# Two-layer compressed interaction network: the order of loads and weight splits ahead of the first block

**Trace summary.** One profiled execution on the slowest core, in us unless ns is written; L12 is line 12 of the kernel. 1 busy time (PEld: TensorE's weight loads), 2 busy tenths in 40 slices (PEclk: granted clock), 3 DMA queues, 4 the chain that ended last, 5 costly groups with the idle time before them and its releaser, 6 DMA issues.

```text
span 1061.5 us, 15669 instructions
## 1 busy us (share of the span) xinstructions
PE 1018.5 (96%) x3904; PEld 735.5 (69%) x3904; DVE 889.7 (84%) x531; ACT 836.6 (79%) x2644; POOL 947.0 (89%) x290
## 2 busy tenths in 40 slices
PE   4399999999999999999999999999999999999998
PEld 1166777767777677776777777776777777777775
DVE  4578898879889789888889789887988988988986
ACT  1468888878888789787888788887888888878875
POOL 2479999989999899998999999998999999998842
PEclk8699999999999999999999999999999999999999
DMA  7857756758476486846749566575857747674430
GB/s 203 238 147 226 187 166 177 192 150 228 140 202 191 114 223 178 206 135 183 202 131 242 166 166 184 167 193 155 213 149 199 201 131 206 179 194 127 116 85 10
DMA packets 94329, 183.16 MB, mean 173 GB/s; under 512 B 11704, under 2 KB 13048, under 8 KB 94136
## 3 DMA queue, kind: packets, MB, share of 16 engines
q1 hardware_dynamic: 93480, 181.48, 62.5%
q10 hardware_dynamic: 784, 1.05, 0.4%
HBM read 98.17 MB, written 0.39 MB: 93 GB/s over the span
## 4 chain that ended last, share of the span: by engine, by line
PE 83%; issue 5%; ACT 3%; SPq 3%; POOL 2%; DMA 2%; DVE 1%; ACTq 0%; POOLq 0%; DVEq 0%
PE y L552 19%; PE y L566 18%; PE y L526 10%; PE y L573 10%; PE y L559 10%; PE y L529 5%; PE y L579 5%; PE xb L539 5%; PE y L501 1%; ACT y1r L365 1%; DMA za<-w_far 1%; POOL al L294 1%; ACT unused L357 1%; DMA rot<-x_rows 1%; SPq L175 1%
## 5 line engine op out<-in xcount | busy, mean ns | idle before, releaser
L476 DVE TENSOR_TENSOR zb<-xb,hid 128x2048 f32<-128x2048 f32 x128 | 294.4, 2300 | 100.0 <-PE xb L539 90.4
L294 POOL TENSOR_TENSOR al<-za,ah 128x1024 fp32r<-128x1024 f32 x128 | 307.9, 2405 | 45.0 <-ACT ah L379 45.0
L481 DVE TENSOR_TENSOR bl<-zb,bh 128x1024 fp32r<-128x1024 f32 x256 | 301.0, 1218 | 36.0 <-ACT bh L373 31.3
L290 POOL TENSOR_TENSOR sql<-rot,sqh 128x2048 fp32r<-128x2048 f32 x61 | 283.6, 4649 | 20.4 <-ACT sqh L343 19.8
L285 POOL TENSOR_TENSOR rot<-x,rot 128x2048 f32<-128x2048 f32 x62 | 286.6, 4623 | 14.7 <-DMA rot<-x_rows 14.7
L476 DVE TENSOR_TENSOR za<-xb,hid 128x2048 f32<-128x2048 f32 x128 | 292.0, 2281 | 0.0
L373 ACT ACTIVATE bh<-zb 128x1024 fp32r<-128x1024 f32 x256 | 250.0, 1038 | 35.3 <-DVE zb L476 16.1
L566 PE MATMUL y<-za,w1n 128*128 128x512 f32 x512 | 240.9, 593 | 0.0
L552 PE MATMUL y<-bh,w1h 128*128 128x512 f32 x512 | 201.9, 394 | 4.0 <-ACT bh L373 4.0
L552 PE MATMUL y<-bh,w1l 128*128 128x512 f32 x512 | 201.6, 394 | 0.0
L365 ACT ACTIVATE y1r<-y,bias 128x64 f32<-128x64 f32 x512 | 152.3, 322 | 33.5 <-PE y L579 33.5
(11 more groups left out here) (44 smaller groups left out, 1098.7 us busy)
## 6 DMA issues: line engine op xcount, KB each, us to landing
rot<-x_rows SPq DMA_DIRECT2D x256, 256.0 KB, 4.0
hid<-y0r SPq DMA_DIRECT2D x256, 256.0 KB, 4.3
x<-x_rows SPq DMA_DIRECT2D x64, 256.0 KB, 4.1
xs<-xqh SPq DMA_DIRECT2D x32, 256.0 KB, 5.8
xs<-xql SPq DMA_DIRECT2D x32, 256.0 KB, 6.8
xq<-x_rows SPq DMA_DIRECT2D x30, 256.0 KB, 4.5
xm<-x_rows SPq DMA_DIRECT2D x30, 128.0 KB, 4.9
za<-w_tiles SPq DMA_DIRECT2D x1, 1024.0 KB, 7.3
```

Of the source, the lines that this page charges most:

```text
L290: nc.gpsimd.tensor_tensor(sql[:, m % 2], rot[:, m % 2], sqh[:, m % 2], ALU.subtract).then_inc(s_sql, 1)
L294: nc.gpsimd.tensor_tensor(al[:, v // 2], za[:, v // 2, 2:4], ah[:, v // 2], ALU.subtract).then_inc(s_al, 1)
L476: nc.vector.tensor_tensor(to, fields, hid8[:, b % 2], ALU.mult).then_inc(s_m, 1)
L481: nc.vector.tensor_tensor(bl[:, v // 2, k], zb[:, k], bh[:, v // 2, k], ALU.subtract).then_inc(s_bl, 1)
```

**Timings so far.**

| | before |
|---|---|
| median of three runs | 1062.67 us (1061.88 to 1062.87) |
| the profiled execution: time | 1063.27 us |
| the profiled execution: span | 1061.5 us |
| TensorE matmul busy | 1018.5 us (96%) |
| GpSimd busy | 947.0 us (89%) |
| VectorE busy | 889.7 us (84%) |
| ScalarE busy | 836.6 us (79%) |
| mean granted TensorE clock | 0.984 |

**Reference program.**

```python
def _cin(x, weights, biases):
    B, F, D = x.shape
    hidden = x
    finals = []
    for i, (w, b) in enumerate(zip(weights, biases)):
        size = w.shape[0]
        z = jnp.einsum('bhd,bfd->bhfd', hidden, x).reshape(B, hidden.shape[1] * F, D)
        y = jax.nn.relu(jnp.einsum('bcd,oc->bod', z, w) + b[None, :, None])
        if i != n_layers - 1:
            hidden, direct = (y[:, :size // 2, :], y[:, size // 2:, :])
        else:
            direct = y
        finals.append(direct)
    return jnp.concatenate(finals, axis=1).sum(-1)
```

**Change tried.** Layer 0's second weight array (w0b) is loaded by ScalarE's queue behind w0a instead of by SyncE's. Layer 1's weights are loaded ahead of block 1's x, and ScalarE makes their high parts before the first iteration instead of behind the first relu. On ScalarE, the split of layer 0's rest weights comes first, then that of group 0's products, layer 1's weights and layer 0's weights; VectorE makes layer 0's low part last. In an iteration ScalarE now runs the relu and the sums of a block ahead of the split of a group's products (xq_high), where both occur. SyncE issues block 2's loads behind the copies of block 0's hidden rows instead of ahead of them.

```diff
             load(0, 0)
-            sp.dma_start(w0b, w0_far[0:512, :].rearrange("(j p) o -> p j o", p=P)).then_inc(s_w0_in, 16)
...
             sp.dma_start(bias1[:, :], b1).then_inc(s_b_in, 16)
+            sp.dma_start(za[:, 0].rearrange("p k c -> p (k c)"), w1_tiles).then_inc(s_w1_in, 16)
             load(1, 0)
-            sp.dma_start(za[:, 0].rearrange("p k c -> p (k c)"), w1_tiles).then_inc(s_w1_in, 16)
...
                 if 0 <= n <= LAST:
                     copy_y0(n, past)
-                if 2 <= m + 2 <= LAST and b >= -SQ_AHEAD:
+                if n == 0:
+                    load(2, 0)
+                if 3 <= m + 2 <= LAST:
                     load(m + 2, past)
...
             act.dma_start(w0a, w0_near[0:512, :].rearrange("(j p) o -> p j o", p=P)).then_inc(s_w0_in, 16)
 
+            act.dma_start(w0b, w0_far[0:512, :].rearrange("(j p) o -> p j o", p=P)).then_inc(s_w0_in, 16)
             act.wait_ge(s_ones, 1)
...
+            act.wait_ge(s_wr_sum, 1)
+            nc.scalar.activation(wr_high[:, :], rs[:, :], ACT.Copy).then_inc(s_wr_high, 1)
             xq_high(0, 0)
+            act.wait_ge(s_w1_in, 16)
+            for k in range(0, NS, 2):
+                v, q = SPLIT_TILES[k]
+                nc.scalar.activation(w1h[:, k:k + 2], w1raw[:, v, q:q + 2], ACT.Copy).then_inc(s_w1_high, 1)
             act.wait_ge(s_w0_sum, 1)
             nc.scalar.activation(w0h[:, :, :], w0s[:, :, :], ACT.Copy).then_inc(s_w0_high, 1)
-            act.wait_ge(s_wr_sum, 1)
-            nc.scalar.activation(wr_high[:, :], rs[:, :], ACT.Copy).then_inc(s_wr_high, 1)
-
-            def split_w1():
-                act.wait_ge(s_w1_in, 16)
-                for k in range(0, NS, 2):
-                    v, q = SPLIT_TILES[k]
-                    nc.scalar.activation(w1h[:, k:k + 2], w1raw[:, v, q:q + 2], ACT.Copy).then_inc(s_w1_high, 1)
...
+                if 0 <= n <= LAST:
+                    relu0(n, past)
+                    for i in range(SB):
+                        sum0(n, i, past)
                 if b % GROUP == 2 and 1 <= b // GROUP + 2 < GROUPS:
                     xq_high(b // GROUP + 2, past)
-                if 0 <= n <= LAST:
-                    relu0(n, past)
-                    if n == 0:
-                        split_w1()
-                    for i in range(SB):
-                        sum0(n, i, past)
...
             nc.vector.tensor_tensor(rs[:, :], ra, rb, ALU.add).then_inc(s_wr_sum, 1)
-            dve.wait_ge(s_w0_high, 1)
-            nc.vector.tensor_tensor(w0l[:, :, :], w0s[:, :, :], w0h[:, :, :], ALU.subtract).then_inc(s_w0_low, 1)
             dve.wait_ge(s_wr_high, 1)
...
                                         ALU.subtract).then_inc(s_w1_low, 1)
+            dve.wait_ge(s_w0_high, 1)
+            nc.vector.tensor_tensor(w0l[:, :, :], w0s[:, :, :], w0h[:, :, :], ALU.subtract).then_inc(s_w0_low, 1)
             dve.wait_ge(s_w1_low, NS // 2)
```

**Forecast.** TensorE was taken to bound most of the span (96% busy), from 119.44 us on; a start some 10 us sooner, minus about 1 for block 2's loads, gives 9 us and a forecast of 1053.5 us, between 1050.0 and 1059.0.

**Effect.** The kernel now needs 0.74% more time.

| | before | after |
|---|---|---|
| median | 1061.91 us (1060.77 to 1062.87, 5 runs) | 1069.82 us (1067.22 to 1073.13, 5 runs) |
| ratio to before | | 1.0074, 95% interval 1.0052 to 1.0096 |
| profiled execution: time, span | 1063.27, 1061.5 us | 1073.13, 1071.3 us |

The changed kernel is slower by 0.74%: little, but its interval lies clear of 1. Its profiled execution is the slowest of its five, so the loss in the trace (9.8 us) is larger than that of the medians (7.91 us).

What follows compares the result with a forecast made beforehand.

Steps and rivals of the forecast that it cites:

- block 0's relu directly behind its y0: At the start: block 0's relu can start when y0 is done, at 29.70 us or one to two sooner, instead of 38.55.
- the point at which TensorE becomes the limit some 9 us sooner: End of the start's chain, 119.44 us before the change: 10 us sooner at the first layer-1 product minus about 1.
- GpSimd would follow: In the chain up to 119.44 us: GpSimd can keep up with earlier loads, since it idles for them, 7.20 us once.
- the first layer-1 product near 36 to 37 us: At the start, on VectorE: layer 1's first product starts there instead of at 46.99 us, some 10 us sooner.
- the earlier w0b: At the start: loading w0b earlier lets block 0's relu begin one to two us before 29.70 us, an estimate.
- the 6.55 us: Behind block 0's relu: time from its end until the hidden rows' copies land, taken to be the same after the change.
- the "about 1" us: Block 2's loads: its x queues behind the hidden copies, so one or two us may be lost; about 1 was subtracted.
- From 119.44 on the gain stays to the end: From 119.44 us, where TensorE takes over as the limit, to the kernel's end: the summed gain of 9 us is kept.
- The prediction's way to a slower end: Block 2's loads land several us late, GpSimd never catches up, its load waits stay: about 1065 us; chance of slower 0.04.

**Why the prediction was wrong.**

**The main cause.** In the profiled executions the change gained 9.84 us at the start and lost 19.69 us at the five jumps back of the hardware loop, which runs six times over eight blocks. It lost them because w0b's load, moved to ScalarE's queue, is one more ScalarE instruction ahead of the loop. With that load alone put back on SyncE's queue the kernel took 1053.82 us, 0.9919 of the kernel before (0.9903 to 0.9936); with the load put back and one ScalarE instruction added that copies a column nobody reads, 1071.88 us; and that instruction added to the kernel before raised it from 1062.62 to 1079.63 us.

**How one instruction costs 3.7 to 4.9 us a jump.** Behind each jump ScalarE stands still twice. The second pause behaves as if it came at a fixed place in its code: with one instruction more ahead of the loop it comes earlier in the loop. It moved from behind the second of two copies (bh, the high parts that layer 1's matmuls read) to the place between them, at all five jumps of every kernel that had the extra instruction. At the first jump a pause of 1.97 us that TensorE's remaining work had covered became a pause of 2.62 us in which TensorE waited 2.40 us.

**What the clock adds.** After that wait TensorE's granted clock is 0.63 on average from 224 to 232 us: it runs at the lower of its two levels (1.2 GHz, matmul starts 0.43 us apart instead of 0.23), then at 1.00 again. In the changed kernel with ScalarE's old order in the loop put back (a group's split ahead of the relu), the first jump kept its clock at 1.00 and took 34.75 us for two blocks, while the others, with the clock lowered, took 36.2 to 36.4 us. So of the 3.7 us that a later jump costs more than before, about 2 us are the wait and 1.5 to 1.6 us the clock. At the first jump of the changed kernel the clock was low for longer, and two blocks took 37.66 us.

**What the pauses are.** Each of them holds one instruction packet of the DMA queues. This is so for both pauses behind each of the five jumps in all six kernels that ran: one packet of 8 KB on queue q14, and ScalarE starts again at a nearly fixed time after the packet's end, 1.58 to 1.67 us in the first pause, 1.30 to 1.33 us in the second where it lies between the copies and 1.42 to 1.44 us where it lies behind them. Behind the first jump of the kernel before, the packets run from 226.73 to 227.23 and from 231.05 to 231.37 us, and ScalarE starts at 228.89 and 232.79. That fits pauses in which ScalarE waits for its next stretch of code, but the profile does not say which engine a packet is for, so this part is argued from the times and not shown. The Trainium skill, "Runtime: NRT & Kernel Launch", section "Instruction fetch mechanics", states that a taken branch to a target outside the current window of code forces a fetch before execution goes on. The first pause fits that (3.46 us ahead of the first copy, with a packet in it); whether the jump's target lay outside that window no run here shows.

**Where the prediction was right.** It put block 0's relu directly behind its y0, and the relu came 0.09 us after y0's end instead of 8.85 us. It put the point at which TensorE becomes the limit some 9 us sooner (9.84 measured). It said that GpSimd would follow, since it idles for loads: a wait of 7.20 us shrank to 0.61. It gave 1053.5 us, and the changed kernel with w0b's load alone put back, so without the extra ScalarE instruction, took 1053.82 us.

**Where it was lucky.** It put the first layer-1 product near 36 to 37 us, and 37.16 was measured, but two terms of that sum were off and nearly cancelled. Block 0's y0 was done 2.89 us sooner, not one to two, and the earlier w0b, to which the prediction put this down, brought only some 0.6 us of it: with w0b's load back on SyncE's queue the relu began at 27.48 instead of 26.90. The copies of the hidden rows landed 9.43 us after the relu's end (27.59 to 37.02), not the 6.55 us that were carried over from the kernel before. And the "about 1" us that it took off for block 2's late loads was not lost where TensorE takes over: 9.83 us gained at the first product were 9.84 us there.

**Where it was wrong.** One step failed: "From 119.44 on the gain stays to the end", 119.44 us being the time from which TensorE sets the pace. It took for granted that the change does nothing to the loop, since TensorE sets the pace there. The instructions in the loop hardly changed, but their place in ScalarE's code did, and for that the five jumps cost 19.69 us more. The kernel before showed the pauses already (3.46 us at the jump, and 1.97 us put down to "issue" two copies later), and that they cost TensorE little: two blocks across a jump took 32.78 us instead of 31.16. The prediction did not ask what they would cost one instruction earlier.

**The rivals.** The prediction's way to a slower end, block 2's loads landing late and GpSimd never catching up, did not happen: GpSimd formed block 2's products from 40.18 us instead of 38.35, but those of block 4 already from 61.45 instead of 71.15. Nor was the new order of ScalarE's work in the loop to blame: with the old one put back the changed kernel took 1068.88 us, against 1069.82 us. And moving w0b's load was worth nothing at the start: the first product began at 37.16 us with it, and at 37.03 without it.

**What to carry to other kernels.**

Where a kernel has a hardware loop, count the instructions that a change puts on an engine ahead of the loop, and read in the trace what the engine does behind each jump: an idle time put down to "issue" there was, in this kernel, a pause with a fixed place in the code, and one instruction more moved it ahead of work that another engine waits for. When a change in the start shows its gain in the trace and the end doesn't, compare the period of the blocks across the jumps. Here the loss was removed by moving one instruction back to another queue, at no cost to what the change was meant to do: 1069.82 us became 1053.82 us.

**What was not expected of the hardware.**

One copy of one column on ScalarE, in its idle time near 7 us, made the kernel 17 us slower (1062.62 to 1079.63 us). ScalarE's second pause behind a jump came after one copy or after two, according to the number of instructions ahead of the loop, and lasted 1.8 to 2.8 us. A wait of TensorE of 2.4 to 2.6 us between the two copies was followed by the lower clock at most jumps, but at the first jump of two kernels, the two with one more ScalarE instruction ahead of the loop and ScalarE's old order in it, the clock stayed at 1.00 after waits of 2.50 and 2.53 us; why it stayed was not tried.
